# TensorE products that nobody reads, in the four pauses of the last tile of own-block attention

### What is the reference?

```python
# x: (32, 32, 512), 1024 rows of 512. cond: paged attention over a cache (not touched by the change)
h = cond(x, Wq, Wk, Wv, Wo, ...)
# attn: 32 heads of 16, within each of the 32 sequences of 32 rows, on the output of cond
qkv = clip(h @ w_qkv.T, -8, 8); q, k, v = split(qkv)
q, k = layer_norm(q), layer_norm(k)
scores = where(causal, q @ k.T / sqrt(16) + alibi, -inf)
x = x + (softmax(scores) @ v) @ w_out.T
# cond2: a causal convolution of length 512 by lag kernels, masked by length
y = (irfft(rfft(x * mask) * rfft(kernel)) + x * mask * D) * mask
# ffn: a base product and experts of rank 16, weighted by sparsemax of a router
x = x + y @ W_base.T + b_base + experts(y)
```

### Which lines change?

Behind the loop TensorE waits until the last projection's banks have been clipped, and then issues products of 128 x 128 by 128 x 512 from tiles that lie in SBUF into bank 0: 28 ahead of turning the probabilities, 2 ahead of attending, 3 ahead of the output product and 6 ahead of turning the masked sum. No instruction reads what they write. Nothing else is changed.

```diff
+            def idle_products(count):
+
+                for i in range(count):
+                    nc.tensor.matmul(bank(m, QKV), exact(ct_high[:, 0:P]), exact(wqk_high[:, 0, 0, :]), start=True, stop=True)
+
...
                 output(tile)
                 score(tile + 1)
                 turn_um(tile)
+            pe.wait_ge(clipped, 3 * TILES + LEAD)
+            idle_products(28)
             turn_probs(TILES - 1)
+            idle_products(2)
             attend(TILES - 1)
+            idle_products(3)
             output(TILES - 1)
+            idle_products(6)
             turn_um(TILES - 1)
```

### Where does the old version spend its time?

One profiled execution on the slowest core, in us unless ns is written; L12 is line 12 of the kernel. 1 busy time (PEld: TensorE's weight loads), 2 busy tenths in 40 slices (PEclk: granted clock), 3 DMA queues, 4 the chain that ended last, 5 costly groups with the idle time before them and its releaser, 6 DMA issues. The chain is left out here.

```text
span 1474.9 us, 30397 instructions
## 1 busy us (share of the span) xinstructions
PE 1370.4 (93%) x8272; PEld 1116.8 (76%) x8272; DVE 951.4 (65%) x2582; ACT 818.4 (55%) x2122; POOL 734.9 (50%) x946
## 2 busy tenths in 40 slices
PE   5999999989999999999999999998989988999698
PEld 4878888867788788878788877887878864666496
DVE  2687888866666666666666666666980018888427
ACT  3488999975555555555555555555422324555312
POOL 2087677774554545555454555544856642122022
PEclk9999999989999999999999999999999999999899
DMA  8554343356777877877787787774111150000341
GB/s 194 138 138 131 107 142 112 117 148 195 222 226 232 244 228 220 252 220 225 232 242 231 221 253 223 223 232 121 51 36 50 50 200 3 0 0 0 118 161 57
DMA packets 246169, 228.40 MB, mean 155 GB/s; under 512 B 28944, under 2 KB 209328, under 8 KB 244336
## 3 DMA queue, kind: packets, MB, share of 16 engines
q1 hardware_dynamic: 216080, 134.70, 31.5%
q0 software_dynamic: 30048, 93.20, 20.9%
HBM read 200.45 MB, written 27.34 MB: 154 GB/s over the span
## 5 line engine op out<-in xcount | busy, mean ns | idle before, releaser
L861 DVE CUSTOM_DVE_ANT_0 wk<-psum,wk 128x544 f32<-128x544 f32 x256 | 185.5, 725 | 208.2 <-PE psum L773 192.1
L249 POOL DMA_INDIRECT gathered_values<-in_v,idx_now x256 | 259.8, 1015 | 109.5 <-issue 58.3
L892 ACT ACTIVATE wk<-psum 128x512 f32<-128x512 f32 x256 | 152.9, 597 | 259.7 <-PE psum L779 259.7
L793 PE MATMUL psum<-wk,gathered_values 128*128 128x128 f32 x2048 | 270.7, 276 | 1.3 <-ACT wk L892 1.3
L793 PEld LDWEIGHTS psum<-wk,gathered_values 128*128 128x128 f32 x2048 | 248.9, 192 | 1.7 <-ACT wk L892 1.7
L419 POOL TENSOR_SCALAR roped<-raw,wk 128x128 f32<-128x128 f32 x320 | 185.1, 595 | 121.6 <-DVE raw L596 121.2
L886 ACT ACTIVATE wk<-wk,small 128x544 f32<-128x544 f32 x256 | 191.7, 749 | 31.2 <-DVE small L865 7.8
L772 PE MATMUL psum<-gathered_keys,qb 128*128 128x288 f32 x512 | 171.2, 416 | 39.7 <-DMA gathered_keys<-in_kT 37.0
L628 PE MATMUL psum<-w_high,x_high 128*128 128x512 f32 x384 | 159.0, 414 | 15.9 <-DVE w_low L540 10.4
L779 PE MATMUL psum<-ident,wk 128*128 128x128 f32 x1024 | 155.2, 274 | 0.4 <-DVE wk L841 0.2
L773 PE MATMUL psum<-gathered_keys,qb 128*128 128x256 f32 x512 | 153.7, 382 | 0.0
(11 more groups left out here) (254 smaller groups left out, 2544.7 us busy)
## 6 DMA issues: line engine op xcount, KB each, us to landing
gathered_keys<-in_kT SPq DMA_DIRECT2D x1024, 64.0 KB
q_dram<-stage_q SPq DMA_DIRECT2D x64, 256.0 KB, 2.3
qb<-q_dram POOLq DMA_DIRECT2D x32, 512.0 KB, 5.6
gathered_values<-in_w SPq DMA_DIRECT2D x11, 1024.0 KB, 5.5
wo_raw<-in_wo SPq DMA_DIRECT2D x32, 256.0 KB, 2.6
big<-lag_dram SPq DMA_DIRECT2D x32, 256.0 KB, 5.7
v_dram<-stage_v SPq DMA_DIRECT2D x64, 64.0 KB, 1.9
k_dram<-stage_q SPq DMA_DIRECT2D x16, 256.0 KB, 2.3
```

Source lines behind the costliest of these rows:

```text
L249: pool.indirect_dma_start(out=value_block(m, half, k), out_offset=None, in_=t["v"].rearrange("a g k n -> (a g k) n"), in_offset=bass.Indir ...
L793: ins = nc.tensor.matmul(out_bank(j // HALF)[:, r * P:(r + 1) * P], value_block(m, slot, k)[:, r * D:(r + 1) * D], probs_t[:, j % 2, k * P ...
L861: nc.vector.tensor_tensor_reduce(out=masked[:, j % 2, :], in0=scores_bank(j), in1=mask[:, j // HK, :], scale=1.0, scalar=-3.0e38, op0=ALU. ...
L892: nc.scalar.activation(probs_t[:, j % 2, :], turned_bank(), ACT.Copy).then_inc(p_copied, 1)
```

### What were the times without the change?

| | |
|---|---|
| median of 3 executions | 1482.19 us |
| the executions | 1482.19, 1476.61, 1482.72 us |
| profiled execution, its own time | 1476.57 us |
| span of the profile | 1474.9 us |
| TensorE busy | 1370.4 us (93%) |
| VectorE busy | 951.4 us (65%) |
| ScalarE busy | 818.4 us (55%) |
| GpSimd busy | 734.9 us (50%) |
| mean granted clock | 0.981 |

### Faster or slower?

Run time stayed within half a per cent, down by 0.41%.

Over 22 executions the changed kernel has a median of 1472.6 us (1468.07 to 1476.11), and the kernel before, in 22 executions beside it, 1477.82 us (1471.85 to 1484.35). The ratio is 0.9959, 95% interval 0.9946 to 0.9973: 0.41% faster, 4.0 to 8.0 us. The ratio itself is inside the half per cent; its interval reaches to 0.54%. All ratios leave out slow executions, of which there was one, in the variant with 12 products: 1575.74 us at a mean granted clock of 0.843.

What follows compares the result with a forecast made beforehand. Behind the loop everybody waits for TensorE, slowed by its fallen clock. Getting back 5.1 us less 0.2 us of overlap gives 4.9 us; from the upper group, 1482.2 to 1482.7, that led to 1477 us, range 1470.5 to 1480.

Steps and rivals of the forecast that it cites:

- the idle time of 7.32 us costs the clock: TensorE's pause behind the loop, until the softmax is done: granted clock falls from 1.00 to 0.50, slowing the path's products.
- the path gets back 5.1 us less 0.2 us of overlap: Turning, attend and output of the last tile at full clock: 5.1 us back, less 0.2 for later fillers, leaves 4.9.
- one term: Turning the last tile's probabilities: 1.97 us would become 1.09 if the clock held at 1.00.
- 2, 3 and 6 products fit pauses of about 0.6, 0.7 and 1.6 us: Fillers ahead of attend, output and the last turning: 0.46, 0.69 and 1.4 us long, with 0.2 us off for overlap.
- the convolution starts earlier by all of it: Behind the last tile: Toeplitz transfers have ended by 1383, so the convolution moves up by the whole 4.9 us, feed-forward too.
- the low clock at the feed-forward's start stays: Start of the feed-forward, behind another pause of 2.19 us: the clock stays low there despite the change.
- strongest way to be wrong: Clock falls later, in output or convolution: up to 11.9 us slow work returns, fillers add about 1, 1483 us; no chance given.
- two groups: Whole kernel before: three times at 1476.6 and 1482.2 to 1482.7 us, so the new kernel falls near 1471.7 or 1477.5.

### Why was the prediction right, and where its sum was off?

The main cause: with 28 products in the idle time ahead of the last tile's probabilities, TensorE's granted clock stays at 1.00 (2.4 GHz) where it had fallen to 0.50 (1.2 GHz), and the products that follow it on the path run in about half the time. From the loop's end to the first product of the convolution it took 23.45 us before and 18.89 us after, 4.56 us less. All executions give a ratio of 0.9959 (0.9946 to 0.9973), 4.0 to 8.0 us. Four variants of the kernel show that it is the clock, two of them in the first point:

- With the 28 products in the first pause and nothing in the three later ones it took 18.82 us and a ratio of 0.9955; with the first pause left empty and only the three later ones filled, 24.17 us and 0.9987, with 1 in the interval.
- With the same instructions, those of the first pause 16 columns wide in place of 512, the clock fell and it took 24.26 us (ratio 0.9985, 1 in the interval). Instructions alone, or their code, bring nothing.
- With 14 wide products, the last 4.1 us of the pause idle, the clock fell in that rest and it took 22.62 us (ratio 0.9987, 1 in the interval).

In all the traces turning the probabilities takes 1.9 to 2.0 us at 0.50 and 1.0 to 1.1 us at 1.00. The executions without a trace agree as far as they can: the mean granted clock over the whole kernel has a median of 0.981 in 35 executions of the kernel before and of 0.987 both in 22 of the changed kernel and in 12 with the 28 products alone, but of only 0.9825 where just the later pauses are filled and with the narrow products, and of 0.9835 with 14. 13.7 us at 0.50, as in the trace of before, take 0.005 off such a mean.

A fifth variant doesn't fit so simply. With 12 wide products issued only in the second half of the pause the clock fell 1.9 us into the idle time and came back under these products, before the path's own; the path's products ran at 1.00 (1.03 us for the turning), but TensorE took the probabilities 2.0 us late, behind its fillers, and the time from the loop's end to the convolution was 20.81 us. Yet its ratio to the kernel before is 0.9960 (0.9943 to 0.9976), that of the full fill. Its one trace explains 2.6 us, the interval begins at 3.6 us; where the rest comes from is open.

Point by point:

- That the idle time of 7.32 us costs the clock, and that 28 products fit it and hold it: right. They ended 0.94 us ahead of the probabilities.
- That the path gets back 5.1 us less 0.2 us of overlap: the mechanism is right, and one term was too large. By the starts of the steps, attend to output went from 4.33 to 2.79 us and output to the last turning from 7.85 to 5.23 us, 1.54 and 2.62 us where 1.57 and 2.68 were forecast. Turning to attend went from 1.90 to 1.48 us, 0.42 us where 0.88 was forecast. Between these two stands ScalarE's copy of half of the probabilities, 0.60 us for each half at either clock (one half in the first row, of before, both in the second, of the changed kernel); with no filler there at all it was 1.44 us. A busy time that is halved is worth its half only where TensorE alone sets the next start.

```profile
1384.51 0.60 ACT L1467 ACTIVATE wk<-psum 128x512 f32<-128x512 f32 x1 [4.11 <-PE psum L1366]
1388.10 1.09 ACT L1477 ACTIVATE wk<-psum 128x512 f32<-128x512 f32 x2 [3.65 <-PE psum L1366]
```

- That 2, 3 and 6 products fit pauses of about 0.6, 0.7 and 1.6 us, for 0.2 us of overlap: the first pause was over-sized, 0.35 us where the other two were 0.69 and 1.57. All the same the 11 products cost under 0.1 us together (18.82 us without them, 18.89 with them), and they show no gain in the kernel's time (ratio 0.9955 without, 0.9959 with).
- That the convolution starts earlier by all of it, and that the low clock at the feed-forward's start stays: right. That fall is in every trace. It was shorter in the changed kernel's trace (about 3.4 us against 6.8), and the feed-forward took 43.1 us there against 44.0 before; in the six variants that were traced it took 43.7 to 44.7 us with nothing changed in it, so I take this for scatter.
- The forecast's strongest way to be wrong was that the clock is held through the pause and falls later all the same, at the whole price. In this kernel's trace it doesn't. But with the 28 products of the first pause alone, and with these and the 6 of the last, it fell for about 3.4 us at the start of the convolution, which then took 30.4 us in place of 28.9. So this can happen, at a price of 1.5 us and not of the whole gain.
- The absolute time, 1477 us forecast and 1472.6 measured: the step that was off is the reading of three times before as two groups, 1476.6 and 1482.2 to 1482.7, of which the forecast took the upper. Over 22 executions they spread from 1471.85 to 1484.35 with a median of 1477.82, 4.4 us under the median of the three. The gain was well sized (4.9 us forecast, 4.56 in the trace, 4.0 to 8.0 over all executions), the level it was taken from was not; that 1472.6 still lies in the range of 1470.5 to 1480 is owed to a range that was wide enough for either group.

Two more things stay open. The three kernels in whose traces the path's products were still slow (only the later pauses filled, narrow products, 14 products) all lie 0.13 to 0.15% under the kernel before; each interval holds 1, so no gain is shown. And each kernel has one trace, so how often 14 or 12 products are enough isn't known. With 14, four of ten executions took 1470.8 to 1473.7 us at a mean clock of 0.985 to 0.987 and six took 1478.2 to 1483.8 us at 0.980 to 0.984, which hints that it is enough in some.

### What carries over to other kernels?

Where an idle time of TensorE of several us stands ahead of a chain in which everybody waits for it, look at the granted clock behind the pause; work that nobody reads, ready early and writing to a free bank, gave back here over a third of the chain's TensorE time (4.56 of 11.9 us, for 28 products that cost nothing here). Fill the pause nearly whole, and end ahead of the data: in its trace a first half filled left 22.6 of 23.5 us, and a second half filled ran mostly at 0.50 itself and held the path up by 2.0 us, though over all its executions that kernel was no slower than the full fill (ratio 0.9960 and 0.9959). Take off what other engines do between the steps at their own speed, and don't read groups into three times of a kernel that spreads by 12 us.

### What did the runs show of the hardware that was not expected?

How long an idle TensorE keeps its clock was not one number. It fell 5.1 us into the idle time with nothing in the pause, 1.9 us into it with the fill at the end, 2.3 us behind the last of 14 products, and, in two kernels, at the start of the convolution behind pauses of no more than 1.6 us; it came back between 0.7 us (14 products in the pause) and 5.2 us (the kernel before) into the output product. The Trainium skill, "TensorE: Matmul & The Clock Gate", Part 1: The HAM clock gate, says that the monitor does not count instructions and that what it looks at runs freely and is not reset by a kernel, so that the point of the change varies between runs. On the first the traces agree: the number of instructions was the same in the kernel that held the clock and in the one with narrow products that lost it. On the second they show that the idle time ahead of a fall was 1.9 us in one kernel and 5.1 us in another; no run here shows how it varies between executions of one kernel, and with nothing in the pause it was 5.1 us in both traces.

What ran while the clock was low: in the kernel before, 5.5 us of turning and attending from 1383.35 to 1388.9, and the clock stayed at 0.50; in the kernel with the second half of the pause filled, 128x512 products from 1382.99 on, and it was back at 1.00 at 1387.2.
